# Layer 1 attention with the heads in pairs in the two halves of TensorE's rows, and the softmax guard as the exponential's bias

### Which function is being tuned?

```python
x = L0_attn_query                       # (16, 2048, 1024)
# layer 0
xn = layernorm(x)
x = x + L0_attn(xn) * silu(L0_ffn(xn))
# layer 1: 16 heads of 64, causal
xn = layernorm(x)
q, k, v = (heads(xn @ W.T + b) for W, b in ((Wq, bq), (Wk, bk), (Wv, bv)))
scores = einsum('bhqd,bhkd->bhqk', q, k) / sqrt(64)
scores = where(k_pos > q_pos, -inf, scores)
p = softmax(scores)
s = einsum('bhqk,bhkd->bhqd', p, v).reshape(...) @ Wo.T + bo
x = x + s * silu(einsum('bsi,oi->bso', xn, sign(weight)))
```

### Which lines change?

The steps of the attention are laid out anew. A step was one head and two key blocks; it is a pair of heads and one key block. Queries and keys of a pair are loaded as 128 partitions, and the two score matmuls have 64 rows each, partitions 0 to 63 and 64 to 127, and write to two banks. The row of ones and the bound for each query are gone: one bound is computed for each pair of heads and chunk, and given to the exponential as its bias, in a new unit (the 35th) in which a small matmul spreads it over the partitions. The two accumulators belong to the two heads of a pair, so the next pair uses the same two. The values of both heads lie side by side. The fillers are laid out for each pair: the first two behind its second step, the others over the rest. VectorE divides before it works on the fillers of a step.

```diff
 def att_steps():
...
+    return [(q4, jb, 512 - 128 * max(0, jb - 4 * q4), jb >= 4 * q4)
+            for q4 in range(4) for jb in range(4 * q4 + 4)]
...
 def fill_order():
...
-        for i, x in enumerate(items):
-            fills[t0 + n * i // len(items)].append(x)
+        n //= NPR
+        for p in range(NPR):
+            a, b = len(items) * p // NPR, len(items) * (p + 1) // NPR
+            for i, x in enumerate(items[a:b]):
+                at = 1 if i < 2 else 1 + (i - 1) * (n - 1) // (b - a - 1)
+                fills[t0 + n * p + at].append(x)
...
     def u_pe(e, C, u):
...
+        elif u == 34:
+            e.wait_ge(b_out, C + 1)
+            mm = e.matmul(ps[:, 0:8], ones8, b_dg, start=True, stop=True)
...
     def b_dve(e, C):
...
-        e.tensor_scalar(b_neg[:, 512 * c:512 * c + 512], b_ssq, -1.0, None, ALU.mult).then_inc(b_out, 1)
+        e.tensor_scalar(b_nm, b_pr, -0.125, 30.0, ALU.mult, ALU.add).then_inc(*vs.up())
+        e.wait_ge(*vs.at())
+        e.tensor_scalar(b_nm, b_nm, 0.0, None, ALU.min).then_inc(*vs.up())
+        e.wait_ge(*vs.at())
+        e.tensor_scalar(b_dg, identf, b_nm, None, ALU.mult).then_inc(b_out, 1)
...
     def visit_sp(e, bl, v):
...
+        row, c0, c1 = D * bl + 128 * p, 512 * k, 512 * k + 512
+        e.dma_start(out=qt[z], in_=qf_d[row:row + 128, c0:c1]).then_inc(h_in[z], 16)
+        e.dma_start(out=kt[:, b0:b0 + c1], in_=kf_d[row:row + 128, 0:c1]).then_inc(h_in[z], 16)
+        for h in range(2):
+            g = NH * bl + 2 * p + h
+            e.dma_start(out=vcols(b0, c1)[:, :, V_AT[h]:V_AT[h] + HD],
+                        in_=vsc[g * S:g * S + c1, :].rearrange("(j p) c -> p j c", p=128)
+                        ).then_inc(h_in[z], 16)
...
     def S_pe(e, t):
...
-        for jb, off, q0, w in blocks:
-            mm = e.matmul(ps_s[t % 2][:, off:off + w], kt[:, b0 + 128 * jb:b0 + 128 * jb + 128],
-                          qt[z][:, q0 - 512 * q4:q0 - 512 * q4 + w], start=True, stop=True)
+        for h in range(2):
+            rows = slice(64 * h, 64 * h + 64)
+            mm = e.matmul(ps_s[t % 2][:, 512 * h:512 * h + w],
+                          kt[rows, b0 + 128 * jb:b0 + 128 * jb + 128], qt[z][rows, 512 - w:512],
+                          start=True, stop=True)
         mm.then_inc(h_S, 1)
...
     def O_pe(e, t):
...
+        for h in range(2):
+            if first and m >= 2:
+                e.wait_ge(h_on, 2 * (m - 2) + h + 1)
+            v0 = 2 * b0 + 256 * jb + 128 * h
+            mm = e.matmul(ps_o[h][:, 512 - w:512], vt[:, v0:v0 + 128],
+                          PT[t % 3][:, 512 * h:512 * h + w], start=first, stop=last)
         mm.then_inc(h_O, 1)
 
     def E_act(e, t):
...
-        e.activation(PT[t % 3][:, 0:tot], ps_s[t % 2][:, 0:tot], AF.Exp, scale=0.125).then_inc(h_E, 1)
+        e.activation(grp(PT[t % 3], 512)[:, :, 0:w], grp(ps_s[t % 2], 512)[:, :, 0:w], AF.Exp,
+                     bias=b_sh[:, 8 * C + p:8 * C + p + 1], scale=0.125).then_inc(h_E, 1)
...
     def rinv_act(e, t):
...
+        for h in range(2):
+            if m >= 2:
+                e.wait_ge(h_on, 2 * (m - 2) + h + 1)
+            e.activation(rinv[h], ps_o[h][64:128, :], AF.Ln).then_inc(h_ln, 1)
+        for h in range(2):
+            e.wait_ge(h_ln, 2 * (m - 1) + h + 1)
+            e.activation(rinv[h], rinv[h], AF.Exp, scale=-1.0).then_inc(h_rinv, 1)
```

More of the change, by code:

```diff
@@ L79, in att_steps @@
 def att_steps():
[L81 to L88, removed]
+    return [(q4, jb, 512 - 128 * max(0, jb - 4 * q4), jb >= 4 * q4)
+            for q4 in range(4) for jb in range(4 * q4 + 4)]
 STEPS = att_steps()
-NST = len(STEPS)
-NT1 = NST * 16
-PASSES = (((0,), (1,), (2,), (3,)),) * 2
+NPR = NH // 2
+NT1 = len(STEPS) * NPR
+NC = 4
 def att_order():
-    out, m4, masks = [], -1, 0
+    out, m, masks = [], 0, 0
     for bl in range(2):
[L104 to L111, removed]
+        for k in range(NC):
+            for p in range(NPR):
+                m += 1
+                mine = [x for x in STEPS if x[0] == k]
+                for i, (q4, jb, w, diag) in enumerate(mine):
+                    masks += 1 if diag else 0
+                    out.append((bl, NPR * k + p, k, p, q4, jb, w, diag, m, masks, i == 0,
+                                i + 1 == len(mine)))
     return out
 ATT = att_order()
-FIRST = {(x[0], x[1]): t for t, x in enumerate(ATT) if x[9]}
+FIRST = {(x[0], x[1]): t for t, x in enumerate(ATT) if x[10]}
 VISITS = sorted(FIRST)
-NU = 34
-NC = 4
-T0 = [FIRST[P // NC, 16 * (P % NC)] for P in range(8)] + [2 * NT1]
+NU = 35
+T0 = [FIRST[P // NC, NPR * (P % NC)] for P in range(8)] + [2 * NT1]
 def spread(units, halves):
@@ L139, in fill_order @@
         items, t0, n = spread(units, halves), T0[C - 1], T0[C] - T0[C - 1]
-        for i, x in enumerate(items):
-            fills[t0 + n * i // len(items)].append(x)
+        n //= NPR
+        for p in range(NPR):
+            a, b = len(items) * p // NPR, len(items) * (p + 1) // NPR
+            for i, x in enumerate(items[a:b]):
+                at = 1 if i < 2 else 1 + (i - 1) * (n - 1) // (b - a - 1)
+                fills[t0 + n * p + at].append(x)
         if C < 8:
-            fills[t0 + n - 1] += [("u", C, u) for u in range(26, NU)]
+            fills[T0[C] - 1] += [("u", C, u) for u in range(26, NU)]
     return fills
@@ L161, in visit_sets @@
     for bl, v in VISITS:
-        p, z = v // 16, v % 16 % NSETS[v // 16]
+        p, z = v // NPR, v % NPR % NSETS[v // NPR]
         c0 = (512, 1024, 2048, 2048)[p] * z
@@ L179, in load_points @@
     for n, (bl, v) in enumerate(VISITS):
-        at = max(at, n - NSETS[v // 16] + 1, -1)
+        at = max(at, n - NSETS[v // NPR] + 1, n - v % NPR - 1, -1)
         points.setdefault(max(at, -1), []).append((bl, v))
@@ L239, in build @@
     gain_bc = sbuf("gain_bc", 128, 1, F32)
-    ones_row = sbuf("ones_row", 1, 128, F32)
+    ones8 = sbuf("ones8", 8, 128, F32)
+    ones_row = ones8[0:1, :]
     bias_pp = sbuf("bias_pp", 128, 32, F32)
     eps_c = sbuf("eps_c", 128, 1, F32)
-    bsel = sbuf("bsel", 128, 16 * EC, BF16)
+    bsel = sbuf("bsel", 128, 8 * EC, BF16)
     bo_bc = sbuf("bo_bc", 128, D, F32)
@@ L338, in build @@
     u_g1 = [m(2 * D).bitcast(F32) for _ in range(2)]
-    qt = [m(512)[0:65, :] for _ in range(4)]
-    kt, vt = m(2 * S)[0:65, :], m(2 * S)
+    qt = [m(512) for _ in range(4)]
+    kt, vt = m(2 * S), m(4 * S)
     PT = [m(1024) for _ in range(3)]
@@ L343, in build @@
     opair = [m(512), m(512)]
-    b_ssq = m(1024).bitcast(F32)[0:16, :]
-    b_neg = m(S)[0:16, :]
-    b_kc, b_km = front_small[0:16, 112:116], front_small[0:16, 116:117]
+    b_sh = front_small[:, 0:64]
+    b_kc, b_km, b_qm, b_pr, b_nm = [front_small[0:8, a:b] for a, b in (
+        (112, 116), (116, 117), (117, 118), (118, 119), (119, 120))]
+    b_dg = front_small[0:8, 120:128]
     ot = [m(D), m(D)]
@@ L602, in setup_dve @@
     def setup_dve(e):
-        e.memset(ones_row, 1.0).then_inc(ones_set, 1)
+        e.memset(ones8, 1.0).then_inc(ones_set, 1)
         e.memset(eps_c, 1e-5)
@@ L607, in setup_dve @@
         for oc in range(EC):
-            e.memset(bsel[0:64, 18 * oc:18 * oc + 1], 1.0)
-            e.memset(bsel[64:128, 18 * oc + 1:18 * oc + 2], 1.0)
+            e.memset(bsel[:, 9 * oc:9 * oc + 1], 1.0)
     def setup_pe(e):
@@ L1582, in evac @@
         C, u = n // NU, n % NU
-        return (u_si, 8 * C + u - 25) if u >= 26 else (u_ev, 26 * C + u + 1)
+        return (u_si, 8 * C + u - 25) if 26 <= u < 34 else (u_ev, 27 * C + min(u, 26) + 1)
     def bank(*item):
@@ L1617, in u_pe @@
             for oc in range(EC):
-                mm = e.matmul(ps[0:16, :], bsel[:, 16 * oc:16 * oc + 16], u_sqk[u - 24][oc],
+                mm = e.matmul(ps[0:8, :], bsel[:, 8 * oc:8 * oc + 8], u_sqk[u - 24][oc],
                               start=(oc == 0), stop=(oc == EC - 1))
+        elif u == 34:
+            e.wait_ge(b_out, C + 1)
+            mm = e.matmul(ps[:, 0:8], ones8, b_dg, start=True, stop=True)
         else:
@@ L1645, in u_dve @@
                 e.wait_ge(b_out, C)
-            e.tensor_copy(b_ssq, ps[0:16, :]).then_inc(u_ev, 1)
+            e.tensor_reduce(b_qm, ps[0:8, :], AX.X, ALU.max).then_inc(u_ev, 1)
         elif u == 25:
             e.wait_ge(u_ps, n + 1)
-            e.tensor_reduce(b_kc[:, C % NC:C % NC + 1], ps[0:16, :], AX.X, ALU.max).then_inc(u_ev, 1)
+            e.tensor_reduce(b_kc[:, C % NC:C % NC + 1], ps[0:8, :], AX.X, ALU.max).then_inc(u_ev, 1)
         elif u < 24:
@@ L1657, in u_dve @@
             e.tensor_tensor(u_v[t % 2][:, cs], ps, bv_bc[:, cs], ALU.add).then_inc(u_ev, 1)
+        elif u == 34:
+            e.wait_ge(u_ps, n + 1)
+            e.tensor_copy(b_sh[:, 8 * C:8 * C + 8], ps[:, 0:8]).then_inc(u_ev, 1)
     def u_act(e, C, u):
-        if u < 26:
+        if u < 26 or u == 34:
             return
@@ L1694, in b_dve @@
         e.wait_ge(*vs.at())
-        e.tensor_scalar(b_ssq, b_ssq, b_km, None, ALU.mult).then_inc(b_max, 1)
```

(85 more changed lines are left out.)

### What does the profiler show before the change?

The page is one execution under the profiler, slowest core; times in us unless marked ns, Lnnn a source line. Parts: engine busy times, 40 slices in busy tenths (PEclk is TensorE's granted clock), DMA queues, the critical chain, the costliest instruction groups (busy, mean ns, idle before and its releaser), DMA issues.

```text
span 3333.3 us, 48078 instructions; the slowest of 8 cores (3308.5 to 3333.3 us)
## 1 busy us (share of the span) xinstructions
PE 2746.7 (82%) x14270; PEld 1312.0 (39%) x14270; DVE 2124.9 (64%) x3204; ACT 1903.5 (57%) x2596; POOL 305.9 (9%) x514
## 2 busy tenths in 40 slices
PE   3366656677668899999999998799999989999886
PEld 1233333333334444444444443344343334444332
DVE  7899999965564777877777776344342335534223
ACT  5677777664453244444444445167676755667674
POOL 0000011110010000000000000221111112211000
PEclk9977777889899999999999998899999999999998
DMA  7433344443864112212212215544555445755454
GB/s 231 136 116 118 119 166 153 158 160 112 270 234 163 41 55 76 74 54 77 73 55 76 73 55 186 157 116 102 155 125 143 102 129 167 181 146 129 124 143 149
DMA packets 327905, 424.91 MB, mean 127 GB/s; under 512 B 221276, under 2 KB 231516, under 8 KB 325478
## 3 DMA queue, kind: packets, MB, share of 16 engines
q1 hardware_dynamic: 284454, 276.58, 30.4%
q0 software_dynamic: 43200, 145.26, 12.1%
HBM read 276.39 MB, written 145.23 MB: 126 GB/s over the span
## 4 chain that ended last, share of the span: by engine, by line
PE 57%; issue 17%; ACT 9%; DVE 9%; DMA 6%; SPq 1%; ACTq 0%; DVEq 0%; POOL 0%; POOLq 0%
PE ps_u L1393 8%; PE ps_o L1400 8%; PE ps_s L1415 7%; PE ps_s L1763 6%; PE ps_u L1624 5%; PE ps_u L1612 5%; PE ps_o L1777 5%; ACT mem L1788 3%; PE ps_u L1861 3%; DVE mem L432 3%; PE ps_s L1242 3%; PE ps_s L530 2%; DMA mem<-mem 2%; PE ps_u L998 2%; DMA mem<-x_in 1%
## 5 line engine op out<-in xcount | busy, mean ns | idle before, releaser
L1788 ACT ACTIVATE mem<-ps_s 128x1024 bf16<-128x1024 f32 (+2 forms) x640 | 547.5, 895 | 280.5 <-PE ps_s L1763 268.9
L1763 PE MATMUL ps_s<-mem 65*128 65x512 bf16 (+3 forms) x1280 | 344.2, 350 | 74.1 <-ACT mem L1788 50.9
L530 PE MATMUL ps_s<-identb_sb,mem 128*128 128x128 bf16 x2016 | 185.1, 250 | 235.7 <-ACT mem L560 103.2
L1777 PE MATMUL ps_o<-mem 128*128 128x512 bf16 (+3 forms) x1280 | 344.7, 350 | 1.9 <-DVE mem L1795 1.6
L1415 PE MATMUL ps_s<-mem 128*128 128x512 bf16 x1408 | 340.2, 385 | 0.0
L1393 PE MATMUL ps_u<-mem 128*128 128x512 bf16 (+1 forms) x1536 | 337.4, 363 | 2.8 <-DMA mem<-xqT 2.8
L1400 PE MATMUL ps_o<-mem 128*128 128x512 bf16 (+1 forms) x1536 | 336.3, 362 | 0.0
L1489 ACT ACTIVATE mem<-ps_u 128x512 f32<-128x512 f32 x192 | 107.9, 562 | 381.5 <-PE ps_u L1393 239.8
L530 PEld LDWEIGHTS ps_s<-identb_sb,mem 128*128 128x128 bf16 x2016 | 154.0, 113 | 287.3 <-issue 267.1
L1612 PE MATMUL ps_u<-mem 128*128 128x512 bf16 x1024 | 249.0, 389 | 21.9 <-DVE mem L1636 21.9
L1624 PE MATMUL ps_u<-mem 128*128 128x512 bf16 x1024 | 244.1, 392 | 16.8 <-ACT mem L1667 16.8
(11 more groups left out here) (179 smaller groups left out, 4012.6 us busy)
## 6 DMA issues: line engine op xcount, KB each, us to landing
mem<-x_in SPq DMA_DIRECT2D x64, 512.0 KB, 4.4
mem<-x_in SPq DMA_DIRECT2D x16, 1024.0 KB, 8.2
s_tm<-mem POOLq DMA_DIRECT2D x32, 512.0 KB, 5.0
mem<-s_tm SPq DMA_DIRECT2D x32, 512.0 KB, 5.5
x<-mem POOLq DMA_DIRECT2D x32, 512.0 KB, 7.2
g<-mem POOLq DMA_DIRECT2D x32, 512.0 KB, 3.0
mem<-x SPq DMA_DIRECT2D x32, 512.0 KB, 5.6
mem<-g SPq DMA_DIRECT2D x32, 512.0 KB, 7.0
```

The costliest lines, as they stand in the source:

```text
L530: mm = e.transpose(ps[:, 128 * b:128 * b + 128], x[:, 128 * b:128 * b + 128], identb)
L1763: mm = e.matmul(ps_s[t % 2][:, off:off + w], kt[:, b0 + 128 * jb:b0 + 128 * jb + 128], qt[z][:, q0 - 512 * q4:q0 - 512 * q4 + w], start=Tr ...
L1777: mm = e.matmul(ps_o[m4 % 2][:, q0 - 512 * q4:q0 - 512 * q4 + w], vt[:, b0 + 128 * jb:b0 + 128 * jb + 128], PT[t % 3][:, off:off + w], sta ...
L1788: e.activation(PT[t % 3][:, 0:tot], ps_s[t % 2][:, 0:tot], AF.Exp, scale=0.125).then_inc(h_E, 1)
```

### How long did it take before?

| | |
|---|---|
| median of 3 runs | 3404.14 us (3334.18 to 3570.17) |
| profiled execution | 3334.8 us |
| span of the slowest core, core 1 (all: 3308.5 to 3333.3) | 3333.3 us |
| mean granted TensorE clock, core 1 | 0.930 |
| busy: TensorE / VectorE / ScalarE / GpSimd | 2746.7 / 2124.9 / 1903.5 / 305.9 us |
| exponentials of the scores (L1788) | x640, 547.5 us plus 280.5 us idle before them, 268.9 of it for the scores |
| score matmuls (L1763) | x1280, 344.2 us busy, 350 ns mean |
| value matmuls (L1777) | x1280, 344.7 us busy |
| layer 1's attention, first to last exponential | 2156.6 to 3289.5 us |

### What did the forecast say?

TensorE was taken as the fuller engine in layer 1's attention, with ScalarE the bound in the last block. Sum: 3335 - 93 + 25 - 12 = 3255 us, range 3205 to 3340 us.

### Did it help?

New time over old: 0.9946, so faster.

The changed kernel takes 3318.82 us (median of 17 runs) against 3336.24 us for the kernel before in the same comparison: a ratio of 0.9946, 95% interval 0.9922 to 0.9969. That is 18 us, where 80 us were forecast.

A forecast was written before the change was run, and what follows sets the result against it.

The forecast's parts named there:

- If both stream at once, the score columns are passed in half the time: Layer 1 attention, score matmuls on TensorE: two heads in separate row halves stream together, 232 us of columns falling by 116 us.
- The longer one is ... 93 us less: Layer 1 attention: longer of TensorE's and ScalarE's work per pair, summed over blocks, 99.6 instead of 111.2 us; times eight pairs.
- Exponentials ... keep count and width: Layer 1 attention: exponentials, value matmuls, masks and reciprocals stay the same in count and width; no time change counted.
- In the last block ScalarE was the bound already, and nothing ... is won there: Attention's last block: ScalarE already sets the floor at 17.5 us a pair, so nothing of the 25 us is won there.
- About 4 us, which the two fillers put there cover: Change of head pairs: the next pair waits about 4 us for the last one's reciprocals, hidden by two fillers.
- 10 to 15 us: Score matmuls' waits for transfers, 20.6 us before: fewer, longer visits shorten them, winning this much.
- 25 back: Long attention blocks: both engines nearly level, so fillers leave ScalarE idle; 25 us of the saving taken back.
- 12 less: The sum's 12 us deduction, listed after the 10 to 15 us expected from shorter waits for transfers before the scores.

### Why was the prediction wrong?

**Where the gain went, in short.** The change was forecast to win 80 us and won 18. Two score matmuls of 64 rows do run at once, but each change between 64-row and 128-row work costs TensorE about 0.1 us, twice a step, and that is what the overlap saved: a step of full width takes TensorE 0.858 us instead of 0.866. Also, TensorE sets the pace only in the steps that hold a filler, so most of the forecast saving could not have reached the time. With the scores alone put back over 128 rows, the kernel took 0.9994 of the old kernel's time, against 0.9946 for the changed one: the halves are worth about 16 us (5 to 27 by the intervals), not 93.

**"If both stream at once, the score columns are passed in half the time": the first half held, the sum did not.** The second matmul starts 3 ns after the first, where it was 215 to 218 ns, a saving of 0.215 us. The value matmuls behind them come 0.104 us later than they did, and the scores behind values or a filler 0.096 us later. The prediction took a matmul's cost as its columns alone. The step that failed is the price of the switch, which was in no term of the sum. At a switch the next weight load, of 92 to 98 ns, starts 0.31 us after the matmul ahead instead of 0.002, and so is no longer hidden beside it. In the old kernel with its scores cut from 65 rows to 64, so that nothing overlaps, both delays appear as well (0.308 and 0.311 us) and the kernel took 3430.7 us, ratio 1.0267; a part of that is a lower granted clock in the last block, the seven others grew by 38 us. The Trainium skill, "TensorEngine Tiling (Array Packing)", Key Properties, says that changing the tiling mode drains TensorE; the trace agrees, at about 0.1 us a change. For narrow diagonal steps the balance is negative: 128 columns take an estimated 0.053 us at the same rate, less than one switch.

**"The longer one is ... 93 us less": totals of a pair were compared, where the bound changes from step to step.** The prediction set TensorE's work of a whole pair of heads against ScalarE's and took the larger. That lets TensorE work ahead through all the pair. There are two score buffers only, so it can be two steps ahead. A step without a filler belongs to ScalarE, at 0.92 us an exponential before and 1.00 after; a step with a filler belongs to TensorE, 0.86 us plus 1.73. TensorE's savings count only in the latter. There are 238 fillers in the attention, in 172 steps; 172 x 0.212 us is an estimate of 36 us for the halves, and two switches of 0.1 us take 34 of them back. The kernel that ran the value products in halves too, so that only fillers still switch, shows that the steps without a filler are not TensorE's: TensorE spends 0.65 us on such a step instead of 0.86, its waits for ScalarE before the scores grow from 0.7 to 43.3 us, and the time is 0.9921 of the old, within the interval of the changed kernel. What carries the 16 us that the halves did bring is open: scores that are there sooner for a waiting ScalarE would do it, but no run isolates that. The 93 us also hold a slip. In the two blocks with the shortest steps 1.1 us a pair were taken off, which is all of the time of their 2560 score columns (5 x 0.215 us) and not half; with half throughout, the same sum gives 84 us.

**"Exponentials ... keep count and width": count and columns in all, but not their duration.** There are 640 of them before and after, with the same columns in all (448 of 1024 columns, where 384 were), but the bias became an operand read from memory. An exponential of 1024 columns went from 1023 to 1117 ns, and back to back from 0.920 to 0.997 us. With that operand alone removed they start every 0.904 us, and the kernel took 3294.7 us, ratio 0.9868: 26 us that the prediction had not counted. The Trainium skill, "ScalarE: Activation LUTs", What ACT_TABLE_LOAD costs, gives about 93 ns for each such pointer operand; the trace agrees, with 0.093 us between the paces with and without it.

**"In the last block ScalarE was the bound already, and nothing ... is won there": right for the halves, wrong for the change.** The block took 154.3 us with the halves and 154.8 with the scores over 128 rows. But it had taken 179.3 before, so the rest of the change won 25 us there, more than anything else and in no term of the sum. ScalarE was not full in that block: it was busy for 136.7 of 179.4 us, and the profile of the kernel before showed that (139.6 of the 190 us up to 3290). Each of the block's 16 heads ended with a logarithm and an exponential on ScalarE while TensorE had no filler and waited, and at the head's filler, elsewhere, ScalarE waited, as the kernel before shows there (ScalarE, then TensorE):

```profile
3141.41 0.59 ACT L1806 ACTIVATE mem<-ps_o 64x512 f32<-64x512 f32 x1
3142.09 0.63 ACT L1808 ACTIVATE mem<-mem 64x512 f32<-64x512 f32 x1
...
3150.86 1.02 ACT L1788 ACTIVATE mem<-ps_s 128x1024 bf16<-128x1024 f32 x1 [1.52 <-PE ps_s L1763]
```

```profile
3143.91 0.59 PE L1763 MATMUL ps_s<-mem 65*128 65x512 bf16 x2 [1.36 <-ACT mem L1788]
...
3148.39 1.89 PE L1861 MATMUL ps_u<-mem 128*128 128x512 bf16 x8
```

In the changed kernel those operations of both heads stand beside two fillers, 16 matmuls:

```profile
3195.03 3.62 PE L1878 MATMUL ps_u<-mem 128*128 128x512 bf16 x16
...
3196.64 1.08 ACT L1828 ACTIVATE mem<-ps_o 64x512 f32<-64x512 f32 x2
...
3197.61 1.14 ACT L1831 ACTIVATE mem<-mem 64x512 f32<-64x512 f32 x2
```

ScalarE is then busy 141.7 us of 154.3 in that block. With the fillers spread evenly over the steps the block takes 185.5 us, so it is the fillers' place beside those operations that wins.

**"About 4 us, which the two fillers put there cover": right for the most part.** TensorE's waits for the divisions are 35.9 us in 98 times, 0.4 us each. With the fillers spread evenly they are 172 us and the kernel took 3537.3 us, ratio 1.0576; a part of those 210 us is a lower granted clock, 0.92 where it was 0.99. Waits of the scores for transfers, 20.6 us before, are gone from the list; what that won of the time, where the prediction had 10 to 15 us, no run shows.

**The sum.** Forecast: 93 less, 25 back, 12 less. Shown: the halves 16 less; the bias 26 more; so, if the parts add up, the layout with its fillers some 28 less (18 - 16 + 26), which the medians over the cores put into the last block almost wholly. What ScalarE lost by the fillers in the long blocks, the 25 us, can't be told from the rest. That the 3319 us lie inside the stated range of 3205 to 3340 us is luck in part, since two terms that the prediction did not have, the bias and the last block, nearly cancel. The short blocks lose by the layout: the first went from 80.3 to 89.3 us and the fifth from 101.7 to 107.2, as every pair changes the shared accumulators after only four steps. That last reason is read from the schedule and was not tried alone.

### What carries over to other kernels?

When matmuls of 64 rows stand between matmuls of 128, put the switch into the sum: here about 0.1 us each way, so one pair of 512-column matmuls between two switches saves almost nothing, and shorter ones lose by the same reckoning. Compare engines step by step within the depth of their buffers and not by totals of a longer stretch; what an engine saves in a step that another one paces is gone. And look at each new operand of an instruction on the engine that becomes the bound: a bias from memory cost 26 us here, and the halves were worth about 16. Last, put fillers where the other engine has work that nothing else covers: in the last block their place beside the closing operations of a pair was the largest gain of the change (25 us).

### What did the runs show of the hardware that was not expected?

- Going from 64-row to 128-row matmuls or back delays the next matmul's start by 0.09 to 0.10 us, whether or not two run at once: the weight load there is not hidden (it starts 0.30 to 0.31 us after the matmul ahead, and elsewhere 0.002). Going from 65 rows to 128 or back delays nothing (0.215 us). Matmuls of 64 rows in the two halves start 3 ns apart, and a score pair followed by four 64-row value matmuls takes 0.65 us.
- An exponential with a bias from memory takes 1117 ns for 128x1024, without it 1023 to 1031; back to back 0.997 against 0.904 us.
- Cutting a matmul from 65 rows to 64 made the old kernel 2.7% slower. In 20 us of its last block the granted clock was 0.61, so that it stood at the lower of its two levels, 1.2 GHz, for most of that stretch. TensorE was busy for 18.8 of those 20 us, but with 51 matmuls, each of which lasts longer at that clock, where the changed kernel passed mostly 85 to 90. In the same block the clock was 0.97 in the kernel before and 0.99 in the changed one. Pauses of TensorE alone do not sort the three: over 0.5 us there were 16 in the block with the low clock, 20 in the kernel before and one in the changed kernel. What lowered the clock is open.
- With the fillers spread evenly, the clock fell to 1.2 GHz in a 3.29 us wait of TensorE, and eight matmuls of 512 columns then took 3.62 us instead of 1.89.
